# A two-direction GRU on one core: TensorE's fills and output projections put into other gaps of the step

### What does this kernel compute?

```python
def step(h, xt):                      # one GRU direction; L = 1024 steps, 16 images
    gh = h @ whh.T + bhh
    xr, xz, xn = jnp.split(xt, 3, axis=-1)
    hr, hz, hn = jnp.split(gh, 3, axis=-1)
    r = jax.nn.sigmoid(xr + hr)
    z = jax.nn.sigmoid(xz + hz)
    n = jnp.tanh(xn + r * hn)
    h_new = (1.0 - z) * n + z * h
    return (h_new, h_new)
...
z = seq @ in_w.T + in_b
yf = _gru_dir(z @ gru_wih_f.T + gru_bih_f, gru_whh_f, gru_bhh_f, False)
yb = _gru_dir(z @ gru_wih_b.T + gru_bih_b, gru_whh_b, gru_bhh_b, True)
y = jnp.concatenate([yf, yb], axis=-1) @ out_w.T + out_b
return x + y.reshape(Bx, Hx, Wx, C)
```

### Which lines change?

Bias fills go one step earlier in the block (steps 0 to 3), still in the first gap. Input fills go one step later (steps 2 to 7), still in the second gap. The two projections, which stood in the first and the second gap of step 0, now stand in the second gaps of steps 0 and 1, and the output bias in the first gap of step 4. VectorE's two adds go from steps 3 and 5 to steps 5 and 7.

```diff
-        FILL_BIAS = [None, G_R, G_Z, G_HN, G_N, None, None, None]
-        FILL_INPUT = [None, (G_R, 0), (G_Z, 0), (G_R, 1), (G_N, 0), (G_Z, 1), (G_N, 1), None]
+        FILL_BIAS = [G_R, G_Z, G_HN, G_N, None, None, None, None]
+        FILL_INPUT = [None, None, (G_R, 0), (G_Z, 0), (G_R, 1), (G_N, 0), (G_Z, 1), (G_N, 1)]
...
         def output_bias():
-            mm(Y[:, 0:C], ones3[:, :], obias[:, :])
+            return mm(Y[:, 0:C], ones3[:, :], obias[:, :])
...
                 step(base, r, 0)
+                if filling and FILL_BIAS[s] is not None:
+                    fill_bias(1 - q, FILL_BIAS[s])
+                if s == 4 and done >= 0:
+                    output_bias().then_inc(y_ready, 1)
+                step(base, r, 1)
                 if s == 0 and done >= 0:
                     if done > 0:
                         pe.wait_ge(y_used, 2 * done)
                     project(1 - q, 0)
-                if filling and FILL_BIAS[s] is not None:
-                    fill_bias(1 - q, FILL_BIAS[s])
-                step(base, r, 1)
-                if s == 0 and done >= 0:
-                    output_bias()
-                    project(1 - q, 1).then_inc(y_ready, 1)
+                if s == 1 and done >= 0:
+                    project(1 - q, 1)
                 if filling and FILL_INPUT[s] is not None:
                     fill_input(1 - q, kblk + (q + 1), *FILL_INPUT[s])
...
         project(1, 0)
-        output_bias()
-        project(1, 1).then_inc(y_ready, 1)
+        project(1, 1)
+        output_bias().then_inc(y_ready, 1)
...
-                if s in (3, 5) and kblk + q > 0:
-                    add_output(kblk + q - 1, s // 4)
+                if s in (5, 7) and kblk + q > 0:
+                    add_output(kblk + q - 1, (s - 5) // 2)
```

### What does the profiler show before the change?

One profiled execution on the slowest core, in us unless ns is written; L12 is line 12 of the kernel. 1 busy time (PEld: TensorE's weight loads), 2 busy tenths in 40 slices (PEclk: granted clock), 3 DMA queues, 4 the chain that ended last, 5 costly groups with the idle time before them and its releaser, 6 DMA issues.

```text
span 1900.9 us, 65131 instructions
## 1 busy us (share of the span) xinstructions
PE 1639.2 (86%) x21315; PEld 1248.0 (66%) x21315; DVE 1602.0 (84%) x9056; ACT 1226.8 (65%) x6271; POOL 58.1 (3%) x131
## 2 busy tenths in 40 slices
PE   3558989898989989898998999898988999898987
PEld 2336666666666666666666666666666666666665
DVE  7788888888888888888888888888888888888887
ACT  7935666666666666666666666666666666666665
POOL 4420000000000000000000000000000000000000
PEclk9655555555555555555555555555555555555555
DMA  4200000000000000000000000000000000000000
GB/s 152 67 7 10 11 13 11 13 10 14 11 12 12 11 13 11 14 10 13 11 13 5 12 12 12 12 12 12 10 13 11 12 12 12 12 12 12 10 13 13
DMA packets 40133, 31.27 MB, mean 16 GB/s; under 512 B 3449, under 2 KB 37625, under 8 KB 39801
## 3 DMA queue, kind: packets, MB, share of 16 engines
q1 hardware_dynamic: 39800, 27.13, 4.9%
HBM read 18.73 MB, written 8.39 MB: 14 GB/s over the span
## 4 chain that ended last, share of the span: by engine, by line
PE 68%; DVE 16%; ACT 9%; issue 6%; DMA 0%; DVEq 0%; POOL 0%; SPq 0%; ACTq 0%; POOLq 0%
PE bank L592 67%; DVE bank L875 5%; DVE state L887 4%; ACT rec L496 3%; ACT rpair L490 3%; DVE halves L896 3%; DVE big L866 1%; ACT big L432 1%; ACT zquad L493 1%; DVE rec L902 1%; ACT seq L428 1%; DMA gamma_row<-in_gamma 0%; DVE stats L721 0%; DVE seq L850 0%; DVEq L886 0%
## 5 line engine op out<-in xcount | busy, mean ns | idle before, releaser
L592 PEld LDWEIGHTS bank<-halves,wsplit 128*128 128x128 f16 x18432 | 726.7, 107 | 535.1 <-DVE halves L896 386.7
L592 PE MATMUL bank<-halves,wsplit 128*128 128x16 f16 x18432 | 876.9, 182 | 187.2 <-DVE halves L896 185.1
L887 DVE TENSOR_TENSOR_SCAN state<-zquad,rec 128x64 f32<-128x64 f32 x2048 | 597.2, 292 | 180.4 <-ACT rec L496 134.2
L490 ACT ACTIVATE rpair<-bank 128x16 f32<-128x16 f32 x2048 | 380.5, 186 | 337.7 <-PE bank L592 319.7
L592 PE MATMUL bank<-seq,wcomb 128*128 128x128 f32 x1536 | 593.0, 491 | 0.4 <-DVE seq L850 0.4
L496 ACT ACTIVATE rec<-bank 128x16 f32<-128x16 f32 x2048 | 406.3, 198 | 284.1 <-DVE bank L875 82.3
L875 DVE TENSOR_TENSOR_SCAN bank<-rpair,bank 128x32 f32<-128x32 f32 x2048 | 445.6, 218 | 49.4 <-ACT rpair L490 25.0
L896 DVE SCALAR_TENSOR_TENSOR halves<-state 128x32 f16<-128x32 f32 x2048 | 430.6, 210 | 34.8
L493 ACT ACTIVATE zquad<-bank 128x16 f32<-128x16 f32 x2048 | 406.7, 199 | 19.8
L592 PEld LDWEIGHTS bank<-seq,wcomb 128*128 128x128 f32 x1536 | 385.9, 312 | 1.3 <-DVE seq L850 1.3
L902 DVE TENSOR_TENSOR rec<-state,signs 128x32 f32<-128x32 f32 x2047 | 372.8, 182 | 3.1
(11 more groups left out here) (118 smaller groups left out, 203.5 us busy)
## 6 DMA issues: line engine op xcount, KB each, us to landing
xin<-in_x SPq DMA_DIRECT2D x16, 512.0 KB, 3.7
big<-in_x SPq DMA_DIRECT2D x128, 64.0 KB
out<-big SPq DMA_DIRECT2D x128, 64.0 KB
wih<-in_wiht SPq DMA_DIRECT2D x2, 384.0 KB
con<-in_consts SPq DMA_DIRECT2D x1, 424.0 KB, 5.2
whh<-in_whht SPq DMA_DIRECT2D x2, 192.0 KB
inw<-in_in_w SPq DMA_DIRECT2D x1, 128.0 KB
outw<-in_outwt SPq DMA_DIRECT2D x2, 64.0 KB
```

What stands on the lines that cost most here:

```text
L490: act.activation(rpair[:, e, 2 * B * d:2 * B * (d + 1)].rearrange("p (n k) -> p n k", k=2)[:, :, 1], R[q][:, at:at + B], ACT.Sigmoid, scal ...
L592: return nc.tensor.matmul(o, w, m, start=start, stop=True, skip_group_check=True)
L887: v.tensor_tensor_scan(state[:, d, ring, :], zquad[:, e, cols], rec[:, e, cols], 0.0, ALU.mult, ALU.add).then_inc(state_ready[d], 1)
```

### How fast was the old version?

| | before |
|---|---|
| median of 3 runs | 1904.64 us (1901.84 to 1905.37) |
| profiled execution, own time | 1902.69 us |
| its span in the trace | 1900.9 us |
| TensorE matmul busy | 1639.2 us, 86% of the span |
| VectorE busy | 1602.0 us, 84% |
| ScalarE busy | 1226.8 us, 65% |
| mean granted TensorE clock | 0.516; 0.50 from 145 us on |

### Did it help?

The edit saved 2.9% of the run time.

The kernel after takes 1849.12 us (median of 4 runs, 1847.29 to 1852.0) against 1904.72 us before (4 runs). The ratio is 0.9712, with a 95% interval of 0.9696 to 0.9729: 55.6 us less. The profiled execution took 1848.42 us, with a span of 1846.6 us.

What follows compares the result with a forecast made beforehand. The prediction took steps to be bound by the loop through all three engines, not TensorE's work; 127 times 0.46 us is 58 us, less 3 us, so 1904.6 - 55 gives about 1850 us, range 1841 to 1868 us.

Steps and rivals of the forecast that it cites:

- A projection hides in a long gap: Behind direction 1, a projection (0.81 us) hides like an input fill (0.78 us); first step falls 2.07 to about 1.61 us.
- The short gap is what costs: Work between the two directions lengthens the step: 2.07 us with a projection there, 1.77 us with a 0.60 us bias fill.
- The two long bias fills (0.60 us, in short gaps) cost as much one step earlier: They stay in short gaps, one step earlier, and cost what they cost; a step with one takes 1.77 us.
- The last input fill and VectorE's adds cost nothing where they went: The last input fill moves into the empty gap for nothing; VectorE's adds move to later steps, nothing counted.
- The sum: Over 127 blocks, 0.46 us each gives 58 us at most, less 3 us for projections pushing out steps: about 1850 us.
- The rival, that a projection hides in no gap (1963 us): Two steps of a block take 2.07 us instead of one, about 1963 us; chance of slower 0.04.

### Why was the prediction right?

Forecast were 1850 us, from 1904.6, and 1849.12 us were measured. In each step TensorE has two gaps that take fills and projections: the short gap lies between the matmuls of direction 0 and those of direction 1, the long gap behind direction 1. The main cause: in step 0 of each block, a projection in the short gap made direction 1 late, and an output bias and a projection together overfilled the long gap, which has room for one f32 fill of about 0.8 us and for nothing more. After the change each projection has a long gap to itself. Step 0 fell from 2.06 to 1.63 us on average, and the other steps kept their sum; 127 times 0.43 us is 55 us of the 55.6. What is left of a step is a loop: TensorE waits for VectorE's halves, VectorE's scan for ScalarE, and ScalarE for TensorE's results.

**A projection hides in a long gap: right.** The forecast argued that an input fill of nearly the same duration (0.78 against 0.81 us) costs nothing there. With the projections left out of all blocks but the first and last, the kernel took 1848.4 us against 1849.1: they cost nothing there. That run also shows that TensorE's work is not the limit, since its busy share fell from 89% to 82% with no gain. The Trainium skill, Perfetto Trace Analysis, section "Identifying the Most-Contended Engine", says that a matmul's busy share is no good measure of how near TensorE is to its limit; busy shares of 89% and 82% at one and the same time (1849.1 and 1848.4 us) agree.

**The short gap is what costs: half of the story.** The forecast named work in the short gap as what costs, gave the output bias in the long gap no price of its own, and took back the whole difference of step 0 as one term, 0.46 us. As that difference was measured with both causes in it, the sum held though one cause was missed; that much is luck. The runs split it. With the output bias (0.28 us) put back beside a projection in one long gap, the kernel took 1887.3 us, 38 us more than after. With a projection alone in the short gap of step 0, and the long gap behind it empty, it took 1873.4 us, 24 us more. So the crowded long gap was the larger part, and taking the small bias out of it gave over half of the gain by itself: from the kernel before, that move alone brought 1902.9 down to 1873.6 us. The two costs, 38 and 24 us, add up to more than 55.6 us: with both in one step they overlap. Nor does all work in the short gap cost: direction 1's matmuls start 0.67 us behind direction 0's with the gap empty and with a bias fill of 0.39 us in it, but 0.87 to 0.89 us behind them with a projection or a bias fill of 0.60 us.

**The two long bias fills (0.60 us, in short gaps) cost as much one step earlier: right.** Their steps took 1.78 and 1.76 us on average before, and 1.81 and 1.77 after.

**The last input fill and VectorE's adds cost nothing where they went: right.** The step that took the fill into its empty gap stayed at 1.63 us; the steps that took the adds are at 1.62 and 1.63 us.

**The sum: right in size, wrong in its small terms.** The forecast took 127 times 0.46 us, 58 us, less 3 us for projections that might push out the next step. They push nothing out: without them the kernel took 0.8 us less, within the spread of the runs, and the steps of a block add up to 13.36 us with and without them. The term that was mis-sized is the 0.46 us: one step's 2.07 us was set against the 1.61 us of one undisturbed step, while over the whole trace undisturbed steps average 1.63 us, since a few of them are longer (of the 126 first steps after, four by 0.3 us and four by 0.1 us). With the measured 0.43 us the product is 55 us. The two errors, of about 3 us each, cancel, and that the forecast came within 1 us is luck.

**The rival, that a projection hides in no gap (1963 us), fell** with the two steps that hold one, steps 0 and 1, at 1.63 us each.

How a late direction 1 reaches direction 0 was not forecast. With a projection in the short gap and an empty long gap, TensorE idled 0.48 us and the step still lasted 1.78 us, so the delay does not come through TensorE's queue. The traces show two places for it in VectorE's order: direction 0's halves stand behind direction 1's candidate, and direction 0's next candidate stands behind direction 1's halves. With the first place alone undone, direction 0's matmuls started on time, 1.62 us after the last ones, yet the kernel took 1881.9 us, 8 us more, because the swap made direction 1 later still and the second place passed that on. The same swap in the kernel after, where direction 1 is not late by itself, moved direction 1's candidate back by 0.24 us, left direction 0's matmuls on time, and made the step 0.25 us longer: the second place passes the delay on by itself. The first place was not tested without the second, and whether undoing both would make the short gap free is not shown.

### What carries over to other kernels?

In a recurrence whose steps are bound by a loop of several engines, measure how much filler work each gap takes before the next step moves, and deal the fills out so that no gap holds more; here a long gap takes one f32 fill of 0.8 us free, and a matmul of 0.28 us more makes the step 0.30 us longer. A small matmul beside a large one can cost more than a large one in the wrong place (38 against 24 us), so split a slow step's excess by gap before naming its cause. Busy time tells nothing of this: the total work of the engine was the same before and after, and taking 123 us of it away changed nothing.

### What did the runs show of the hardware?

The bias fills with the same 256 columns took 0.39 us into a bank's contiguous columns and 0.60 us into every second column of another bank. The Trainium skill, PSUM — Partial Sum Buffer, section "Specifications (TRN2)", says that an access pattern that is not contiguous slows matmuls significantly, and these two fills agree. The f32 input fills do not: those into every second column took 0.77 to 0.78 us, like those into runs of 16 contiguous columns.

Swapping two neighbouring VectorE instructions in one step of eight, with no work added, cost 32 us. Halves that wait for a state's scan start 0.33 us after the scan does, and a candidate put behind them starts 0.45 us after the scan, where it used to start 0.21 us after it.
